# Last pairs: moments of the sum on VectorE, normalisation on ScalarE, rotation out in two parts, x loads ahead of stores; in the lead, states split ahead of the second gelu

## Chip, cores and metric

The kernel runs on one NeuronCore of a Trainium2 chip. The metric is device time in microseconds (us). Before the change the median of three runs is 583.57 us. In names of engines PE is TensorE, DVE is VectorE, ACT is ScalarE, POOL is GpSimd, and SP issues the DMA transfers.

## What is computed

For x of shape (4, 2048, 512), two complex state-space scans run over the sequence, one forward and one backward, each with 128 states; their outputs go through gelu and are added to x; the sum is normalised over its 512 columns, multiplied with a ternary weight, added again, and normalised once more.

```python
def _s5(x, ...):                       # once forward, once on the flipped x
    Bu = x.astype(jnp.complex64) @ B_bar.T
    _, xs = jax.lax.associative_scan(_bin_op, (La, Bu), axis=1)
    ys = jnp.real(xs @ C_tilde.T) + D * x
    return jax.nn.gelu(ys, approximate=False)

x = _layernorm(x + y_f + flip(y_b))    # mean and variance over 512, eps 1e-5
x = _layernorm(x + x @ (w_ternary * scale).T)
```

## The kernel before

The sequence of each of the 4 batch rows is cut into 4 chunks of 512 positions. A program of steps q = 0 to 41 is worked by all engines; each engine's instructions have a fixed order, and semaphores tie the engines together. In a step up to four things happen, each for another chunk:

- *u*: TensorE multiplies x with B (24 matmuls into `pu`, L338 to L348; x is split into a high and a low part, x_hi by ScalarE L516 and x_lo by GpSimd L744). VectorE turns the result by a table of phases (`rotate_in`, L926 to L934) into a register set `v`, or leaves it in PSUM where the scan follows at once.
- *scan* number n: VectorE runs two real scans (L954, from `v` in SBUF or from PSUM) and turns the states back (`rotate_out`: two products L962 and L963 with the table, then the two states L969 and L970). ScalarE splits the states, `states_high` (st_hi L522, and a carry L525), GpSimd makes the low part, `states_low` (st_lo L754).
- *y* of scan n, one step after the scan, in two halves e = 0 and 1: ScalarE seeds PSUM with D times x (`seeds`, L538, from x_b, which SP loads per scan, L290), TensorE adds 8 matmuls with st_hi (L368, L370) and then 4 with st_lo (L376), ScalarE applies gelu (L559), GpSimd adds the half to the sum g (L781). I write y(n,e), add(n,e) for these.
- *feed-forward* of a pair of 128-row tiles, from step LEAD = 10 on, one pair a step (pair = q - 10): ScalarE scales the sum into r (`scaled`, L572) and splits it (`high`, s_hi L577; `sum_low` on GpSimd, s_lo L768); TensorE transposes r by an identity matrix into PSUM (L396) and adds 16 matmuls for the two tiles (L406 with s_hi, L411 with s_lo). The moments of the sum before the product give the epsilon term: ScalarE makes two passes over each transposed tile (`sums`, Square L587 and Copy L589 with accumulators, then eps_term L593), and `feed_forward` waits for them (`summed_up`, L404). VectorE takes bn_stats of the product (L976), aggregates (L979), and forms the variance with three small instructions with two SBUF inputs (L986, L988, L991) and neg_mean (L989); GpSimd raises it to the power -0.5 (rstd L761) and makes shift (L763); the final pass res = rstd * tile + shift is ScalarE's up to step TAIL_AT = 31 (L602) and VectorE's from step 32 on (L998). SP stores each tile (L298).

Steps 0 to 9 are the lead (u, scan and y only), 10 to 31 have everything, 32 to 35 have no u (scans 29 to 31 in steps 32 to 34, y 28 to 31), and from ALONE = 36 to END = 41 only pairs are left. For the last pairs the PSUM of `pu` serves beside `pf` in a ring of three sets.

What sets the order around the change:

- ScalarE in a lead step: gelu(n,0), seeds(n,1), x_hi, gelu(n,1), states_high of the step's scan, seeds(n+1,0); in step 9 scaled and high of the first pair come right behind gelu(n,1). Its gelu(n,1) and states_high both wait for the whole of y(n); states_high also waits for the scan.
- GpSimd in a lead step: add(n,0), x_lo twice, add(n,1), states_low.
- VectorE in steps 32 on: scan and rotate_out, then final of the pair before, then result_stats of the step's pair.
- SP in step q: x_b of scan q, x_a, then the two stores of the pair, each waiting for its final. A load of x_b waits for the seeds of two scans earlier and, where that scan's gelu is added to x itself, for its add.
- GpSimd from step 32 on: add(n,0), s_lo of the next pair, st_lo, norm_factors, add(n,1).

Lines that the steps name: `rotate_out` and `result_stats` (VectorE), `sums`, `final`, `states_high` (ScalarE), `load_for_scan` and `store` (SP), `feed_forward` and `transposes` (TensorE).

## Time and profile before

| | us |
|---|---|
| median of three runs | 583.57 |
| lowest and highest run | 583.5 and 586.42 |
| the profiled execution | 585.45 |
| its span, first to last instruction | 583.4 |
| TensorE matmuls busy | 528.1 (91%) |
| VectorE, GpSimd, ScalarE busy | 459.8 (79%), 448.0 (77%), 409.9 (70%) |
| mean granted TensorE clock | 0.978 of 2.4 GHz |

The rows further down are of the profiled execution; its times count from the start of the span. A busy share is a mean over stages with different limits, so the waits and the order in time of each stage are what to read. A wait is put down to the engine whose semaphore came last.

### The profile page before, as it was taken

To read this page: it belongs to the slowest core of one execution; us is meant where nothing else is said; L and a number is where in the kernel's file an instruction comes from. 1 tells how busy PE (TensorE), PEld (TensorE's weight loads), DVE (VectorE), ACT (ScalarE), POOL (GpSimd) and SP (SyncE) were. 2 spreads that over 40 slices of the span, in tenths; PEclk is the share of its full clock that TensorE was granted. 3 is DMA by queue.
4 is the path that set the end of the run, shared out by engine and by line. 5 is a ranking of instruction groups with operands and counts; after the bars stand their busy time and mean duration, and the time that the engine had idled before them with its cause. 6 is when DMAs were issued, how large, how long until landed. Compare 5 with 4: busy or idle time off the path is not lost.

```text
span 583.4 us, 7107 instructions
## 1 busy us (share of the span) xinstructions
PE 528.1 (91%) x2316; PEld 420.0 (72%) x2316; DVE 459.8 (79%) x644; ACT 409.9 (70%) x706; POOL 448.0 (77%) x262
## 2 busy tenths in 40 slices
PE   3899999967999999999999999999999997887874
PEld 1677767646887888787887888778888775665752
DVE  8969899974679677998779777995799775964576
ACT  4645543518877888787878878778878778778671
POOL 7885885856888979697979888897869777978452
PEclk9989999977999999999999999999999999989899
DMA  6524323322441434252433433332432233231112
GB/s 218 214 74 144 133 102 126 116 101 73 144 145 46 172 131 157 73 181 108 150 140 144 146 124 124 136 122 99 156 108 109 108 109 108 94 122 42 68 72 108
DMA packets 20100, 70.71 MB, mean 121 GB/s; under 512 B 2400, under 2 KB 3424, under 8 KB 15712
## 3 DMA queue, kind: packets, MB, share of 16 engines
q1 hardware_dynamic: 20064, 70.27, 34.5%
q8 instruction: 18, 0.29, 0.2%
q14 instruction: 18, 0.15, 0.1%
HBM read 53.48 MB, written 16.78 MB: 120 GB/s over the span
## 4 chain that ended last, share of the span: by engine, by line
PE 58%; DVE 19%; POOL 11%; ACT 5%; issue 5%; DMA 1%; DVEq 0%; POOLq 0%; SPq 0%; ACTq 0%
PE py L376 8%; PE py L368 7%; PE py L370 7%; PE pu L348 7%; PE pu L338 7%; PE pu L343 7%; PE pf L411 6%; PE pf L406 6%; POOL rstd L761 3%; DVE stats L976 3%; PE pf L396 3%; POOL g L781 3%; DVE pu L954 3%; DVE mean_term L986 2%; POOL st_lo L754 2%
## 5 line engine op out<-in xcount | busy, mean ns | idle before, releaser
L368 PE MATMUL py<-st_hi,ct_hi 128*128 128x512 f32 x256 | 105.3, 411 | 9.8 <-ACT py L538 9.6
L559 ACT ACTIVATE g<-py 128x1024 f32<-128x1024 f32 x64 | 65.2, 1018 | 61.5 <-PE py L376 61.5
L781 POOL TENSOR_TENSOR g<-g,x_b 128x1024 f32<-128x1024 f32 x32 | 78.3, 2448 | 36.4 <-ACT g L559 36.4
L370 PE MATMUL py<-st_hi,ct_lo 128*128 128x512 f32 x256 | 102.7, 401 | 0.0
L768 POOL TENSOR_TENSOR s_lo<-g,s_hi 128x1024 fp32r<-128x1024 f32 x32 | 76.8, 2399 | 30.4 <-ACT s_hi L577 30.4
L781 POOL TENSOR_TENSOR g<-g 128x1024 f32<-128x1024 f32 x32 | 77.6, 2429 | 27.9 <-ACT g L559 27.9
L538 ACT ACTIVATE py<-x_b,d_sb 128x512 f32<-128x512 f32 x128 | 83.3, 682 | 9.3 <-DMA x_b<-x_dram 4.1
L926 DVE TENSOR_TENSOR prod<-pu,tab 128x1024 f32<-128x1024 f32 x32 | 39.2, 1225 | 62.6 <-PE pu L348 61.5
L338 PE MATMUL pu<-x_hi,bt_hi 128*128 128x512 f32 x256 | 82.9, 406 | 3.7 <-issue 2.7
L343 PE MATMUL pu<-x_hi,bt_lo 128*128 128x512 f32 x256 | 81.6, 400 | 3.7 <-DVE bt_lo L881 2.1
L348 PE MATMUL pu<-x_lo,bt_hi 128*128 128x512 f32 x256 | 81.3, 400 | 0.1
L754 POOL TENSOR_TENSOR st_lo<-st,st_hi 128x1024 fp32r<-128x1024 f32 x32 | 80.4, 2513 | 0.6 <-ACT st_hi L522 0.6
L376 PE MATMUL py<-st_lo,ct_hi 128*128 128x512 f32 x256 | 72.6, 406 | 8.5 <-POOL st_lo L754 8.5
L744 POOL TENSOR_TENSOR x_lo<-x_a,x_hi 128x1024 fp32r<-128x1024 f32 x30 | 72.0, 2404 | 2.7 <-ACT x_hi L516 2.7
L368 PEld LDWEIGHTS py<-st_hi,ct_hi 128*128 128x128 f32 x256 | 48.9, 191 | 24.2 <-issue 12.3
L376 PEld LDWEIGHTS py<-st_lo,ct_hi 128*128 128x128 f32 x256 | 49.1, 193 | 22.4 <-POOL st_lo L754 10.6
L338 PEld LDWEIGHTS pu<-x_hi,bt_hi 128*128 128x128 f32 x256 | 49.7, 195 | 16.2 <-issue 5.3
L343 PEld LDWEIGHTS pu<-x_hi,bt_lo 128*128 128x128 f32 x256 | 49.5, 194 | 15.8 <-DVE bt_lo L881 2.9
L522 ACT ACTIVATE st_hi<-st 128x1024 fp32r<-128x1024 f32 x32 | 33.9, 1058 | 37.1 <-PE py L376 33.7
L411 PE MATMUL pf<-wc,s_lo 128*128 128x512 f32 x208 | 57.1, 396 | 1.2 <-POOL s_lo L768 1.2
L406 PE MATMUL pf<-wc,s_hi 128*128 128x512 f32 x208 | 57.1, 396 | 0.7 <-ACT s_hi L577 0.7
L348 PEld LDWEIGHTS pu<-x_lo,bt_hi 128*128 128x128 f32 x256 | 49.0, 192 | 11.7 <-DVE x_lo L886 0.6
(129 smaller groups left out, 1026.2 us busy)
## 6 DMA issues: line engine op xcount, KB each, us to landing
x_b<-x_dram SPq DMA_DIRECT2D x32, 1024.0 KB, 5.0
x_a<-x_dram SPq DMA_DIRECT2D x32, 512.0 KB, 3.7
out_dram<-res SPq DMA_DIRECT2D x64, 256.0 KB, 2.1
g<-bt_dram SPq DMA_DIRECT2D x2, 512.0 KB, 5.7
g<-ct_dram SPq DMA_DIRECT2D x1, 1024.0 KB, 8.8
g<-wt_dram SPq DMA_DIRECT2D x1, 1024.0 KB, 7.7
par<-par_dram SPq DMA_DIRECT2D x1, 3.0 KB, 1.6
d_sb<-d_dram SPq DMA_DIRECT2D x1, 4.0 KB, 8.7
```

What stands on the lines that cost most here:

```text
L338: nc.tensor.matmul(pu[:, d, c, :], bt_hi[:, h, 2 * d + c, :], x_hi[:, h, :], start=(h == 0), stop=False)
L343: nc.tensor.matmul(pu[:, d, c, :], bt_lo[:, h, 2 * d + c, :], x_hi[:, h, :], start=False, stop=False)
L348: mm = nc.tensor.matmul(pu[:, d, c, :], bt_hi[:, h, 2 * d + c, :], x_lo[:, h, :], start=False, stop=(h == HB - 1))
L368: nc.tensor.matmul(py[:, k, :], ct_hi[:, 2 * d + c, P * h:P * h + P], st_hi[:, c, :], start=False, stop=False, skip_group_check=True)
L370: nc.tensor.matmul(py[:, k, :], ct_lo[:, 2 * d + c, P * h:P * h + P], st_hi[:, c, :], start=False, stop=False, skip_group_check=True)
L376: mm = nc.tensor.matmul(py[:, k, :], ct_hi[:, 2 * d + c, P * h:P * h + P], st_lo[:, c, :], start=False, stop=(c == 1), skip_group_check=True)
L406: nc.tensor.matmul(bank, s_hi[:, pair % 2, h, P * k:P * k + P], wc[:, h, :], start=False, stop=False, skip_group_check=True)
L411: mm = nc.tensor.matmul(bank, s_lo[:, pair % 2, h, P * k:P * k + P], wc[:, h, :], start=False, stop=(h == HB - 1), skip_group_check=True)
L538: nc.scalar.activation(py[:, k, :], x_b[:, n % 2, h, :], ACT.Identity, scale=d_sb[:, d, h:h + 1]).then_inc(seeded, 1)
L754: nc.gpsimd.tensor_tensor(st_lo[:, :, :], st[:, :, :], st_hi[:, :, :].bitcast(f32), ALU.subtract).then_inc(st_lo_ready, 1)
L768: nc.gpsimd.tensor_tensor(s_lo[:, pair % 2, :, :], g[:, G_SLOT[FEEDS[f][0:2]], :, W * e:W * e + W], s_hi[:, pair % 2, :, :].bitcast(f32), ...
L781: nc.gpsimd.tensor_tensor(total, total, other, ALU.add).then_inc(added, 1)
```

## The change

In steps 32 to 41 the moments of the sum are taken by VectorE (`sum_stats`: bn_stats and bn_aggr of the transposed tile, then r_var = variance * EPS + eps_2) instead of by ScalarE's `sums`; TensorE's feed_forward waits for the bn_stats (r_stats) of each tile. The variance is formed by `variance` from neg_mean and one single-element tensor_scalar for each tile. The final pass goes to ScalarE, one step later, and only the very last tile stays with VectorE. `rotate_out` is cut into `turn_out` (two products) and `states_out` (two states), with the bn_stats of the pair's first tile between them. From step 31 on SP loads x_b for the next step's scan, ahead of the step's stores. On ScalarE the states' split comes behind the seeds of the next y in steps 32 to 34. In the lead states_high comes ahead of gelu(n,1) on ScalarE, and states_low ahead of add(n,1) on GpSimd; scaled and high of the first pair come behind the last lead step. The steps 10 to 31 keep their order. New buffers: stats_r, mv_r, r_var; new semaphores: last_ready, r_stats, r_moments, r_term.

```diff
@@ SP: store, and the loop over steps
-                    sp.wait_ge(final_ready, 2 * pair + k + 1)
+                    if pair == PAIRS[END] and k == 1:
+                        sp.wait_ge(last_ready, 1)
+                    else:
+                        sp.wait_ge(final_ready, 2 * pair + k + 1)
...
-                if scan_of(q):
+                if scan_of(q) and q <= TAIL_AT:
                     load_for_scan(NUMBER[scan_of(q)])
+                if scan_of(q + 1) and q >= TAIL_AT:
+                    load_for_scan(NUMBER[scan_of(q + 1)])
@@ TensorE: feed_forward
-                pe.wait_ge(summed_up, 2 * pair + k + 1)
+                if pair > PAIRS[TAIL_AT]:
+                    pe.wait_ge(r_stats, 2 * (pair - PAIRS[TAIL_AT]) - 1 + k)
+                else:
+                    pe.wait_ge(summed_up, 2 * pair + k + 1)
@@ ScalarE: final, lead, and steps 10 on
-                for k in range(2):
+                for k in range(1 if pair == PAIRS[END] else 2):
...
+                if scan_of(q):
+                    states_high(NUMBER[scan_of(q)])
                 if n is not None:
                     gelu(n, 1)
-                if q == LEAD - 1:
-                    scaled(PAIRS[q + 1])
-                    high(PAIRS[q + 1])
-                if scan_of(q):
-                    states_high(NUMBER[scan_of(q)])
...
-            for q in range(LEAD, ALONE):
+            scaled(PAIRS[LEAD])
+            high(PAIRS[LEAD])
+            for q in range(LEAD, TAIL_AT + 1):
...
+            for q in range(TAIL_AT + 1, ALONE):
+                n = Y_OF[q]
+                gelu(n, 0)
+                seeds(n, 1)
+                if q > TAIL_AT + 1:
+                    final(PAIRS[q - 1])
+                scaled(PAIRS[q + 1])
+                high(PAIRS[q + 1])
                 gelu(n, 1)
                 if scan_of(q):
                     seeds(n + 1, 0)
-                if q <= TAIL_AT:
-                    final(PAIRS[q])
-                if q >= TAIL_AT:
-                    sums(PAIRS[q + 1])
-            for q in range(ALONE, END):
-                scaled(PAIRS[q + 1])
-                sums(PAIRS[q + 1])
-                high(PAIRS[q + 1])
+                    states_high(n + 1)
+            scaled(PAIRS[ALONE + 1])
+            for q in range(ALONE, END + 1):
+                if q < END:
+                    high(PAIRS[q + 1])
+                if q + 2 <= END:
+                    scaled(PAIRS[q + 2])
+                final(PAIRS[q - 1])
+            final(PAIRS[END])
@@ GpSimd: lead
+                if scan_of(q):
+                    states_low(NUMBER[scan_of(q)])
                 if n is not None:
                     add(n, 1)
-                if scan_of(q):
-                    states_low(NUMBER[scan_of(q)])
@@ VectorE
+            def sum_stats(pair):
+                late = pair - PAIRS[TAIL_AT] - 1
+                for k in range(2):
+                    dve.wait_ge(t_done, 2 * pair + k + 1)
+                    V.bn_stats(stats_r[:, k, :], feed_bank(pf, pu, pair, k)).then_inc(r_stats, 1)
+                for k in range(2):
+                    dve.wait_ge(r_stats, 2 * late + k + 1)
+                    op = V.bn_aggr(mv_r[:, k, :], stats_r[:, k, :])
+                op.then_inc(r_moments, 1)
+                dve.wait_ge(r_moments, late + 1)
+                V.tensor_scalar(r_var[:, pair % 2, :], mv_r[:, :, 1], EPS, eps_2[:, 0:1], ALU.mult, ALU.add)\
+                 .then_inc(r_term, 1)
...
+            def variance(pair):
...
+                V.tensor_scalar(neg_mean[:, :], mv[:, :, 0], -1.0, None, ALU.mult)
+                V.tensor_scalar(var[:, 0:1], mv[:, 0, 1:2], r_var[:, pair % 2, 0:1], None, ALU.add)
+                V.tensor_scalar(var[:, 1:2], mv[:, 1, 1:2], r_var[:, pair % 2, 1:2], None, ALU.add)\
+                 .then_inc(var_ready, 1)
...
-            for q in range(TAIL_AT + 1, END + 1):
+            for q in range(TAIL_AT + 1, ALONE):
+                sum_stats(PAIRS[q])
                 if scan_of(q):
                     scan(q)
-                    rotate_out(q)
-                if q > TAIL_AT + 1:
-                    final(PAIRS[q - 1])
-                result_stats(PAIRS[q])
-            final(PAIRS[END])
+                    turn_out(q)
+                tile_stats(PAIRS[q], 0)
+                if scan_of(q):
+                    states_out(q)
+                tile_stats(PAIRS[q], 1)
+                variance(PAIRS[q])
+            sum_stats(PAIRS[ALONE])
+            for q in range(ALONE, END + 1):
+                if q < END:
+                    sum_stats(PAIRS[q + 1])
+                tile_stats(PAIRS[q], 0)
+                tile_stats(PAIRS[q], 1)
+                variance(PAIRS[q])
+            final(PAIRS[END], 1)
```

## Rows read from the trace of the kernel before

**Rows 1.** Waits of PE, 15 to 135 us: total us, times, longest.
```profile
PE py L376 <- POOL st_lo L754: 6.9, 4, 4.4
PE pf L396 <- ACT r L572: 2.1, 1, 2.1
```

**Rows 2.** Waits of PE, 140 to 476 us.
```profile
PE pf L396 <- ACT res L602: 2.9, 6, 1.0
```

**Rows 3.** Waits of PE, 476 to 584 us.
```profile
PE py L368 <- ACT py L538: 8.1, 9, 4.5
PE pu L396 <- ACT r L572: 7.0, 3, 3.6
```

**Rows 4.** Timeline of PE (start, length, idle before); a window: busy by engine, then PEclk.
```profile
121.57 2.07 PE L376 MATMUL py<-st_lo,ct_hi 128*128 128x512 f32 x4 [4.36 <-POOL st_lo L754]
...
133.15 1.09 PE L396 MATMUL pf<-ident,r 128*128 128x128 f32 x8 [2.15 <-ACT r L572]
...
141.06 1.09 PE L406 MATMUL pf<-wc,s_hi 128*128 128x512 f32 x4
...
122.00:128.00 6.00, 6.00 (x16) 4.64 (x16) 5.88 (x6) 2.32 (x3) 2.99 (x1) 0.55 0.00 0
```

**Rows 5.** Timeline of ACT in step 8.
```profile
113.27 1.05 ACT L522 ACTIVATE st_hi<-st 128x1024 fp32r<-128x1024 f32 x1
```

**Rows 6.** Timeline of POOL in step 8.
```profile
118.26 3.26 POOL L754 TENSOR_TENSOR st_lo<-st,st_hi 128x1024 fp32r<-128x1024 f32 x1
```

**Rows 7.** Timeline of DVE in the lead.
```profile
42.40 0.21 DVE L897 TENSOR_SCALAR eps<-inv_scale 128x1 f32<-128x1 f32 x1
...
68.68 2.92 DVE L901 TENSOR_SCALAR g<-g,minus_half_scale 128x2048 f32<-128x2048 f32 x1
...
113.36 6.03 DVE L954 TENSOR_TENSOR_SCAN pu<-rho,carry,v 128x512 f32<-128x512 f32 x2
```

**Rows 8.** Timeline of DVE, POOL and ACT around step 32.
```profile
482.70 2.47 DVE L954 TENSOR_TENSOR_SCAN pu<-rho,carry,v 128x512 f32<-128x512 f32 x2
482.84 1.65 POOL L761 TENSOR_TENSOR rstd<-var,minus_half 128x2 f32<-128x2 f32 x1 [1.40 <-DVE var L991]
...
485.19 1.45 ACT L602 ACTIVATE res<-pf,shift,rstd 128x512 f32<-128x512 f32 x2 [0.88 <-POOL shift L763]
```

**Rows 9.** Timeline of PE, SP and ACT in steps 33 to 36.
```profile
497.24 0.47 PE L368 MATMUL py<-st_hi,ct_hi 128*128 128x512 f32 x1 [0.29 <-ACT py L538]
...
506.75 0.44 SPq L290 DMA_DIRECT2D x_b<-x_dram  x1
...
511.76 1.30 ACT L538 ACTIVATE py<-x_b,d_sb 128x512 f32<-128x512 f32 x2 [4.10 <-DMA x_b<-x_dram]
...
525.29 0.47 PE L368 MATMUL py<-st_hi,ct_hi 128*128 128x512 f32 x1 [0.29 <-ACT py L538]
...
539.73 1.36 PE L396 MATMUL pu<-ident,r 128*128 128x128 f32 x8 [3.58 <-ACT r L572]
```

**Rows 10.** Timeline of DVE and POOL in one of steps 36 to 41.
```profile
550.05 1.40 DVE L976 BATCH_NORM_STATS2 stats<-pu 128x6 f32<-128x512 f32 x2
551.44 2.36 POOL L768 TENSOR_TENSOR s_lo<-g,s_hi 128x1024 fp32r<-128x1024 f32 x1 [2.87 <-ACT s_hi L577]
551.70 2.11 DVE L986 SCALAR_TENSOR_TENSOR mean_term<-plain_sum 128x2 f32<-128x2 f32 x1
554.16 0.69 POOL L761 TENSOR_TENSOR rstd<-var,minus_half 128x2 f32<-128x2 f32 x1 [0.36 <-DVE var L991]
...
558.26 2.10 DVE L986 SCALAR_TENSOR_TENSOR mean_term<-plain_sum 128x2 f32<-128x2 f32 x1
```

**Rows 11.** Timeline of PE and DVE at the end.
```profile
574.57 1.10 PE L406 MATMUL pf<-wc,s_hi 128*128 128x512 f32 x4
575.51 1.09 PE L411 MATMUL pf<-wc,s_lo 128*128 128x512 f32 x4
...
579.32 1.53 DVE L998 TENSOR_SCALAR res<-pf,rstd,shift 128x512 f32<-128x512 f32 x2 [1.08 <-POOL shift L763]
```

More of the change, by code:

```diff
@@ L189, in build @@
         mv = sb("mv", [2, 2])
+        stats_r, mv_r, r_var = sb("stats_r", [2, 6]), sb("mv_r", [2, 2]), sb("r_var", [2, 2])
         mean_term = sb("mean_term", [2])
@@ L234, in build @@
         rstd_ready, shift_ready = sem("rstd_ready"), sem("shift_ready")
-        final_ready, primed = sem("final_ready"), sem("primed")
+        final_ready, last_ready, primed = sem("final_ready"), sem("last_ready"), sem("primed")
+        r_stats, r_moments, r_term = sem("r_stats"), sem("r_moments"), sem("r_term")
         stored = [sem(f"stored_{t}") for t in range(TB)]
@@ L640, in _ @@
                     x_high(splits(q), 0)
-                if q <= TAIL_AT:
-                    sums(PAIRS[q])
+                sums(PAIRS[q])
                 gelu(n, 0)
@@ L648, in _ @@
                 high(PAIRS[q + 1])
-                if scan_of(q):
-                    states_high(n + 1)
+                states_high(n + 1)
+                gelu(n, 1)
+                seeds(n + 1, 0)
+                final(PAIRS[q])
+            for q in range(TAIL_AT + 1, ALONE):
[6 more added lines that the diff above has]
+                high(PAIRS[q + 1])
                 gelu(n, 1)
@@ L955, in scan, with turn_out @@
                 op.then_inc(scanned, 1)
-            def rotate_out(q):
-                b, c, d = s = HALVES[q].scan
-                n = NUMBER[s]
+            def turn_out(q):
+                n = NUMBER[HALVES[q].scan]
+                d = HALVES[q].scan[2]
                 u = pu[:, scan_banks(q), :, :]
@@ L963, in rotate_out, with states_out @@
                 V.tensor_tensor(u, u, wide(d, 1), ALU.mult).then_inc(out_products, 1)
+            def states_out(q):
+                n = NUMBER[HALVES[q].scan]
+                u = pu[:, scan_banks(q), :, :]
                 dve.wait_ge(out_products, n + 1)
@@ L991, in result_stats @@
                 V.tensor_tensor(var[:, :], var_e[:, :], mean_term[:, :], ALU.add).then_inc(var_ready, 1)
-            def final(pair):
-                dve.wait_ge(shift_ready, pair + 1)
-                for k in range(2):
-                    tile = 2 * pair + k
-                    dve.wait_ge(stored[tile % TB], 16 * (tile // TB))
-                    V.tensor_scalar(res[:, tile % TB, :], feed_bank(pf, pu, pair, k), rstd[:, k:k + 1], shift[:, k:k + 1],
-                                    ALU.mult, ALU.add).then_inc(final_ready, 1)
+            def sum_stats(pair):
[10 more added lines that the diff above has]
+                 .then_inc(r_term, 1)
@@ new lines, in tile_stats @@
+            def tile_stats(pair, k):
+                dve.wait_ge(ff_done, 2 * pair + k + 1)
+                V.bn_stats(stats[:, k, :], feed_bank(pf, pu, pair, k)).then_inc(w_stats, 1)
+            def variance(pair):
+                for k in range(2):
+                    dve.wait_ge(w_stats, 2 * pair + k + 1)
+                    op = V.bn_aggr(mv[:, k, :], stats[:, k, :])
+                op.then_inc(w_moments, 1)
+                dve.wait_ge(w_moments, pair + 1)
+                dve.wait_ge(r_term, pair - PAIRS[TAIL_AT])
+                dve.wait_ge(shift_ready, pair)
+                V.tensor_scalar(neg_mean[:, :], mv[:, :, 0], -1.0, None, ALU.mult)
+                V.tensor_scalar(var[:, 0:1], mv[:, 0, 1:2], r_var[:, pair % 2, 0:1], None, ALU.add)
+                V.tensor_scalar(var[:, 1:2], mv[:, 1, 1:2], r_var[:, pair % 2, 1:2], None, ALU.add)\
+                 .then_inc(var_ready, 1)
@@ L1001, in _, with final @@
+            def final(pair, k):
+                tile = 2 * pair + k
+                dve.wait_ge(shift_ready, pair + 1)
+                dve.wait_ge(stored[tile % TB], 16 * (tile // TB))
+                V.tensor_scalar(res[:, tile % TB, :], feed_bank(pf, pu, pair, k), rstd[:, k:k + 1], shift[:, k:k + 1],
+                                ALU.mult, ALU.add).then_inc(last_ready, 1)
             tables_setup()
```

6 lines of the change are left out of this document (4 added, 2 removed).

## Prediction

> **What bounds the kernel now.** I read the waits of TensorE in three stretches, then the timelines of each stretch engine by engine. The middle (steps 10 to 31, some 140 to 476 us) is TensorE's own: it waits 2.9 us there [rows 2]. The change leaves that order as it is, so the middle should only move in time. What can be won lies at both ends. In the lead (steps 0 to 9) TensorE waits four times for st_lo, 6.9 us in all, and once for r [rows 1]. In the tail (32 to 41) it waits 8.1 us for seeds and 7.0 us for r [rows 3].
>
> The reader should see one more thing: VectorE and GpSimd take turns. The two scans at 113.36 took 6.03 us, the same pair in step 32 2.47 [rows 7, 8]; in between the slow pair GpSimd's st_lo took 3.26 instead of some 2.4 [rows 6]. Each scan waited for one GpSimd operation to end, and the next operation waited for the scan. At 551.70 a tiny VectorE instruction with two SBUF inputs lasts 2.11 us, until the s_lo beside it ends [rows 10]. In step 32 it is GpSimd that waits: its power took 1.65 us beside the scan, 0.69 elsewhere [rows 8, 10].
>
> **The lead: states split first.** In each step this swaps a gelu (about 1 us) with the state split (1.05 [rows 5]) on ScalarE, and an add with st_lo (2.36 each [rows 10]) on GpSimd. Where it bites is y(5,0): its state was split by 114.3, its st_lo done only at 121.5, behind an add [rows 5, 6]. TensorE idled 4.36 us and went on at a granted clock of 0.55, that is mostly at 1.2 GHz: four matmuls took 2.07 us against 1.09 [rows 4]. I moved every engine along the steps with the rows' durations. y(n,0) then ends earlier by
> - 1.1 us for n=1, where the wait for st_lo is gone;
> - 1.75 for n=2, and still 1.75 for n=3: VectorE delivers that state only at 84.5, so the split, now ahead of the gelu, waits for it;
> - 3.05 for n=4, again a wait for st_lo gone;
> - 7.4 for n=5: split 109.15, GpSimd free 111.75, one scan in between, st_lo 115.05, matmuls 115.1. TensorE waits 1.1 us instead of 4.36, and I keep its clock up.
>
> y(5,1) ends at 121.65 instead of 131.0 (133.15 less 2.15 [rows 4]). The step after gives some back: r of pair 0 now comes behind split, gelu and seeds: 121.7 + 1.0 + 1.1 + 1.3 + 1.14 = 126.25, where TensorE starts its transposes. It has idled 4.6 us by then; by the row with 4.36 I charge the low clock again, for 8 transposes and 12 matmuls until 132.2. Before, this half ended at 141.06 [rows 4]. **Lead: -8.8 us.** Bounds: -4 if VectorE, which comes only 1.3 to 2.2 us earlier over most of the lead, lets nothing through in the last two steps; -11 if the clock stays up. Who pays for the later add(n,1)? It frees x_b, so loads go out up to 3 us later (76.95 for n=3), land 5 us on [rows 9], and are wanted at 86.65: covered. Uncovered, the 4.10 us wait of [rows 9] is the price.
>
> **Steps 32 to 35.** Off ScalarE go the sums, four passes a step, at L602's 0.73 some 2.9 us; on it come the final's two, 1.45 [rows 8]. VectorE loses its final, 1.53 [rows 11], and gets two bn_stats, two aggregates (1.65 from the first to the instruction behind them [rows 10]) and r_var, about 1.75 a step, ahead of the scan; behind that are queued the rotation, the states, and so TensorE's next y. This moves the scans. In step 32 the pair ran at 482.70 beside the power [rows 8]; now r_var comes at 484.4 and the scans behind it, both beside 2.36 us operations, as the power is short again and st_lo starts at 483.85.
>
> Does r_var wait? It is a tensor_scalar, 128x2, SBUF to SBUF with one input; no row shows one beside a long GpSimd operation. Two rows bound it: L897 (128x1) took 0.21 beside x_lo, L901 (128x2048) waited out an operation, 2.92 [rows 7]. I let r_var and neg_mean (128x2) wait, as L901 does, the same instruction with more than one element, and the two single-element adds into var not, as L897. A gain is excluded, since r_var is new work. "Vector Engine (DVE) Microarchitecture Reference" (5.1, Performance modes) of the Trainium skill has two elements from SBUF run through both ports, and "SBUF — State Buffer" (Who interferes with whom) has such an instruction and GpSimd block each other fully. That rule speaks against this part of the change; no row here shows it at 128x2. By it the sum is the one below, without it rival 1's.
>
> With the waits: r_var 486.2, add to 488.6, scan one, add to 491.9, scan two to 493.0, first half of the rotation to 495.5, one bn_stats, states at 497.4, split 498.45, y(29,0) at 498.55. Before it began at 497.24 [rows 9]: 1.3 lost, and TensorE, idle for 3.7 us, drops its clock once more. The x_b of this step hangs on add(27,1) as before and is there (493.7).
>
> In step 33 the wait for x_b goes, 4.10 us: that load leaves ahead of the stores, at 492 instead of 506.75 [rows 9]. Late next is ScalarE: gelu, seeds, final, scaled, high, gelu, seeds, split; y(30,0) comes at 511.95 instead of 512.6. Step 34 is ScalarE's again, y(31,0) at 524.4 against 525.29. In step 35 r is no longer behind the sums, and the transposes of pair 27 start at 536.5 against 539.73 [rows 9]. **Steps 32 to 35: -3.2 us.** Bounds: -5.4 (rival 1), +1.4 (rival 2).
>
> **Steps 36 to 41.** Before, a step takes 6.56 us (551.70 to 558.26 [rows 10]), a chain of VectorE (stats, waiting for s_lo), GpSimd (power, shift) and VectorE (final, 1.53), with ScalarE's sums beside it. Now ScalarE has high, scaled and final, 3.5 us. TensorE needs 16 matmuls, groups of four 0.94 apart [rows 11], and 8 transposes, 0.95: 4.7. With r_var waiting, a loop is longer: s_lo ends, two bn_stats and aggregates 1.65, var 0.3, power and shift 1.1, next s_lo 2.36, then r_var may run: 5.5 with gaps. bn_stats reads PSUM and releases TensorE ahead of r_var, so TensorE is held by this loop alone. From 536.5: pair 26 done at 541.25, 27 at 546.0 (the loop not yet full), then three of 5.5 and a last one without transposes to 567.0, where it was 576.6 [rows 11]. 30.5 against 36.9: **-6.4 us**; at TensorE's 4.7 some 3 to 4 more.
>
> **The end.** The last two tiles go out on two engines at once, 0.75 instead of 1.53 [rows 11], and var is one instruction shorter: **-0.9 us**.
>
> **Sum.** -8.8 - 3.2 - 6.4 - 0.9 = -19.3. The profiled execution took 585.45 us, 583.4 of them its span: it would take 566.1. The median of the three runs, 583.57, is 1.9 below it; from there, 564.3.
>
> **Rivals.**
> 1. *The 128x2 instructions don't wait* (for: L897; against: L901). Then in step 32 the scans enter at 486.2, states 495.05, y(29,0) 496.85, y(30,0) 509.6, transposes of pair 27 at 534.3, and steps 36 to 41 run at TensorE's 4.7 us; last matmul 561.6. The tail gives 16.0 and all 24.8: 558.8 us. Chance 0.22.
> 2. *More collisions than I count.* neg_mean of step 32 and st_lo(29) come to the port within 0.1 us of each other. If neg_mean loses, the next r_var and a scan each fall behind one more add, and y(30,0) comes at 514.6 after 4.3 idle and at the low clock: +4.6. If half the lead's gain is lost to VectorE as well: +4.4. One of them gives 569, both 573. Chance 0.22.
> 3. *No change: VectorE becomes the cycle of steps 32 to 34*, r_var, neg_mean and both scans waiting each time: 1.75 + 2.4 + 6.0 + 2.4 + 0.6 + 1.3 + 1.0 + 2.7 = 18.2 a step, y(31,0) near 533.9, +8.6, which eats what steps 36 to 41 give, with at most 3 left from the lead: 580 to 583. For: 113.36 [rows 7]. Against: in step 33 the scans meet the short power again. Chance 0.06.
> 4. *Slower.* Same place, but the adds into var wait too, so that five long GpSimd operations a step each hold VectorE: 22.8 a step. y(31,0) comes at 546.4, +21; each of three steps starts at the low clock, +6; less 8.8 and 9.7: 592. It decides from some 20 us a step on. Against it: L897, and that GpSimd has hardly five such operations in a step. Chance 0.04.
>
> **Numbers.** My forecast, 564.3 us, has 0.46 (561 to 568 by itself). The range, 556 to 575, takes in rivals 1 and 2 and the lead's bounds and leaves 3 and 4 out. About 0.5% can be told from no change (580.7 to 586.5): faster 0.91, same 0.05, slower 0.04.
>
> **What would show it.** Right: L376 in the lead hardly waits for st_lo; the transposes of step 10 start near 126 after a wait for r of over 4 us; the middle is as long as before; no y waits for x_b; r_var lasts up to 2.4 us where s_lo runs; steps 36 to 41 take 5.5 us. If r_var shows 0.16 throughout and the steps take 4.7, rival 1 was right. Scans of 5 to 6 us in steps 33 and 34, with y behind VectorE's states, mean rival 2 or 3. I would be wrong altogether if TensorE's 2.9 us of waits in the middle grew.

## The result, and the profile after

| | before | after |
|---|---|---|
| median of the first comparison, us | 583.54 | 565.72 |
| lowest and highest run | 583.45 and 586.42 | 564.48 and 567.05 |
| ratio, 95% interval | | 0.9688 [0.9661, 0.9716] |
| the profiled execution, and its span | 585.45, 583.4 | 564.48, 562.7 |
| mean granted TensorE clock | 0.978 | 0.987 |

The kernel became 17.8 us faster; 564.3 was forecast. In a second comparison it took 565.62, ratio 0.969 [0.9666, 0.9714].

The two profiled executions differ by 20.7 us of span, and 1.9 of that isn't the change's: the setup, up to the end of y(0,1), took 55.06 us before and 53.17 after, with the same instructions. So all parts below are counted from the end of y(0,1) on. Lines have moved: L375, L377 and L383 are the matmuls of y, L403 the transposes, L773 st_lo, L787 s_lo, L800 the adds; L548 are the seeds, L973 the scans, L992 and L993 the two states, L532 their split (st_hi), L1031 r_var, L1047 neg_mean, L612 the final.

| stretch | before, us | after, us | measured | forecast |
|---|---|---|---|---|
| lead: end of y(0,1) to the first product with s_hi in step 10 | 86.00 | 77.10 | -8.90 | -8.8 |
| middle: from there to the transposes of step 32 | 340.12 | 340.22 | +0.10 | 0 |
| steps 32 to 35: to the transposes at the head of the last row | 58.55 | 56.29 | -2.26 | -3.2 |
| steps 36 to 41: to the last four matmuls | 35.78 | 28.35 | -7.43 | -6.4 |
| end: from there to the end of the span | 7.89 | 7.57 | -0.32 | -0.9 |
| sum | 528.34 | 509.53 | -18.81 | -19.3 |

**Lead.** Waits of TensorE in the profile after, 15 to 135 us (total, times, longest), where [rows 1] had 6.9 us in four waits for st_lo and 2.1 for r:

```profile
PE pf L403 <- ACT r L582: 4.6, 1, 4.6
...
PE py L383 <- POOL st_lo L773: 0.9, 1, 0.9
```

The timeline of TensorE after, the lines that answer to [rows 4] (start, length, idle before):

```profile
113.58 1.20 PE L383 MATMUL py<-st_lo,ct_hi 128*128 128x512 f32 x4 [0.95 <-POOL st_lo L773]
...
124.95 1.69 PE L403 MATMUL pf<-ident,r 128*128 128x128 f32 x8 [4.62 <-ACT r L582]
...
130.27 1.09 PE L416 MATMUL pf<-wc,s_hi 128*128 128x512 f32 x4
```

The wait of 4.36 us in the last lead step has shrunk to 0.95, and a new one of 4.62 for r stands behind it. The eight transposes behind that take 1.69 us against 1.09 before, and from there to the first product with s_hi (124.95 to 130.27 us) the granted clock is 0.68, that is partly 1.2 GHz.

Waits are only half of what the lead gave. In this stretch TensorE stood idle for 10.8 us before and for 6.4 after, 4.4 less. The other 4.5 us are matmuls that ran faster: the granted clock of the stretch was 0.92 before and is 0.98 after.

**Middle.** Waits of TensorE, 136 to 468 us, as in [rows 2]:

```profile
PE pf L403 <- ACT res L612: 2.8, 6, 1.0
```

**Steps 32 to 41.** Waits of TensorE, 465 to 563 us, against [rows 3]:

```profile
PE py L375 <- ACT st_hi L532: 5.8, 3, 3.0
PE py L375 <- ACT py L548: 2.6, 6, 1.6
PE pu L403 <- ACT r L582: 1.2, 1, 1.2
```

The 8.1 us of waits for seeds are 2.6 and the 7.0 for r are 1.2, but the split states now hold TensorE for 5.8. Why, the timelines of VectorE, GpSimd and ScalarE in step 32 show ([rows 8] of before):

```profile
473.52 1.98 DVE L1031 TENSOR_SCALAR r_var<-mv_r,eps 128x2 f32<-128x2 f32 x1
475.41 6.80 DVE L973 TENSOR_TENSOR_SCAN pu<-rho,carry,v 128x512 f32<-128x512 f32 x2
...
485.71 0.68 DVE L993 TENSOR_TENSOR st<-prod,pu 128x512 f32<-128x512 f32 x1
...
473.08 2.40 POOL L773 TENSOR_TENSOR st_lo<-st,st_hi 128x1024 fp32r<-128x1024 f32 x1
475.44 2.40 POOL L800 TENSOR_TENSOR g<-g,x_b 128x1024 f32<-128x1024 f32 x1
477.93 3.19 POOL L800 TENSOR_TENSOR g<-g 128x1024 f32<-128x1024 f32 x1
...
483.89 1.30 ACT L548 ACTIVATE py<-x_b,d_sb 128x512 f32<-128x512 f32 x2 [0.94 <-DMA x_b<-x_dram]
486.48 1.06 ACT L532 ACTIVATE st_hi<-st 128x1024 fp32r<-128x1024 f32 x1 [1.29 <-DVE st L993]
```

The scans of steps 33 and 34 (VectorE):

```profile
489.93 2.48 DVE L973 TENSOR_TENSOR_SCAN pu<-rho,carry,v 128x512 f32<-128x512 f32 x2
...
503.54 2.47 DVE L973 TENSOR_TENSOR_SCAN pu<-rho,carry,v 128x512 f32<-128x512 f32 x2
```

In step 32 r_var has two elements and lasts until st_lo ends at 475.48. Then the scans and the two adds go in turn: the pair takes 6.80 us where it took 2.47 beside the power. The states are ready at 486.39, TensorE has waited 3.03 us, and its next matmul takes 0.80 us where the others of this kind take 0.50. In steps 33 and 34 the scans meet the short power, as before in [rows 8]. TensorE's lines of these steps (start of y(29,0), y(30,0), y(31,0), and of the last row):

```profile
487.59 0.80 PE L375 MATMUL py<-st_hi,ct_hi 128*128 128x512 f32 x1 [3.03 <-ACT st_hi L532]
...
501.19 0.50 PE L375 MATMUL py<-st_hi,ct_hi 128*128 128x512 f32 x1 [1.40 <-ACT st_hi L532]
...
514.07 0.50 PE L375 MATMUL py<-st_hi,ct_hi 128*128 128x512 f32 x1 [1.40 <-ACT st_hi L532]
...
526.78 1.09 PE L403 MATMUL pu<-ident,r 128*128 128x128 f32 x8 [1.24 <-ACT r L582]
```

Timelines of VectorE, GpSimd and TensorE in steps 36 to 41, against [rows 10]:

```profile
539.13 1.28 DVE L1025 BATCH_NORM_STATS2 stats_r<-pu 128x6 f32<-128x512 f32 x2
...
540.67 1.95 DVE L1031 TENSOR_SCALAR r_var<-mv_r,eps 128x2 f32<-128x2 f32 x1
...
545.92 1.96 DVE L1031 TENSOR_SCALAR r_var<-mv_r,eps 128x2 f32<-128x2 f32 x1
...
540.21 2.38 POOL L787 TENSOR_TENSOR s_lo<-g,s_hi 128x1024 fp32r<-128x1024 f32 x1
...
545.46 2.39 POOL L787 TENSOR_TENSOR s_lo<-g,s_hi 128x1024 fp32r<-128x1024 f32 x1
...
541.88 1.06 PE L403 MATMUL pu<-ident,r 128*128 128x128 f32 x8 [0.45 <-ACT res L612]
```

r_var again ends with s_lo (542.62 and 542.59), and the distance from one to the next is 5.25 us where it was 6.56. TensorE meets this loop through the final: the transposes wait 0.45 us for res, which stands behind shift and so behind r_var. The end (VectorE and ScalarE), against [rows 11]:

```profile
558.70 0.78 ACT L612 ACTIVATE res<-pf,shift,rstd 128x512 f32<-128x512 f32 x1 [1.18 <-POOL shift L782]
558.70 0.81 DVE L1056 TENSOR_SCALAR res<-pf,rstd,shift 128x512 f32<-128x512 f32 x1 [1.08 <-POOL shift L782]
```

### The profile page after: what moved, and what is told of

The parts are those of the page before. It is cut to its first block, busy times and chain, and to the rows that moved or that the text cites. A ratio compares the mean times of both kernels' runs of the same rounds, so it can differ in the third digit from the quotient of the medians.

```text
span 562.7 us, 7038 instructions
## 1 busy us (share of the span) xinstructions
PE 521.2 (93%) x2316; PEld 415.5 (74%) x2316; DVE 467.3 (83%) x665; ACT 398.2 (71%) x635; POOL 447.6 (80%) x262
## 3 DMA queue, kind: packets, MB, share of 16 engines
q1 hardware_dynamic: 20064, 70.27, 35.8%
## 4 chain that ended last, share of the span: by engine, by line
PE 61%; DVE 19%; POOL 9%; ACT 6%; issue 4%; DMA 0%; POOLq 0%; ACTq 0%; DVEq 0%
PE py L383 8%; PE py L375 8%; PE py L377 8%; PE pu L355 7%; PE pu L350 7%; PE pu L345 7%; PE pf L421 6%; PE pf L416 6%; PE pf L403 3%; DVE pu L973 3%; POOL rstd L780 2%; POOL st_lo L773 2%; DVE r_var L1031 2%; ACT res L612 1%; ACT g L569 1%
## 5 line engine op out<-in xcount | busy, mean ns | idle before, releaser
L375 PE MATMUL py<-st_hi,ct_hi 128*128 128x512 f32 x256 | 105.5, 412 | 9.3 <-ACT st_hi L532 5.8
L377 PE MATMUL py<-st_hi,ct_lo 128*128 128x512 f32 x256 | 102.4, 400 | 0.0
L800 POOL TENSOR_TENSOR g<-g 128x1024 f32<-128x1024 f32 x32 | 80.6, 2523 | 24.3 <-ACT g L569 24.2
L800 POOL TENSOR_TENSOR g<-g,x_b 128x1024 f32<-128x1024 f32 x32 | 78.9, 2465 | 20.9 <-ACT g L569 20.9
L773 POOL TENSOR_TENSOR st_lo<-st,st_hi 128x1024 fp32r<-128x1024 f32 x32 | 79.5, 2485 | 13.7 <-ACT st_hi L532 13.7
L787 POOL TENSOR_TENSOR s_lo<-g,s_hi 128x1024 fp32r<-128x1024 f32 x32 | 77.5, 2421 | 15.2 <-ACT s_hi L587 15.2
L548 ACT ACTIVATE py<-x_b,d_sb 128x512 f32<-128x512 f32 x128 | 83.4, 683 | 6.7 <-DMA x_b<-x_dram 0.9
L345 PE MATMUL pu<-x_hi,bt_hi 128*128 128x512 f32 x256 | 81.4, 400 | 1.0 <-ACT x_hi L526 0.7
L383 PE MATMUL py<-st_lo,ct_hi 128*128 128x512 f32 x256 | 70.4, 396 | 1.9 <-POOL st_lo L773 1.9
L532 ACT ACTIVATE st_hi<-st 128x1024 fp32r<-128x1024 f32 x32 | 33.9, 1060 | 50.1 <-PE py L383 44.2
L375 PEld LDWEIGHTS py<-st_hi,ct_hi 128*128 128x128 f32 x256 | 49.1, 192 | 23.7 <-issue 6.9
L383 PEld LDWEIGHTS py<-st_lo,ct_hi 128*128 128x128 f32 x256 | 47.7, 187 | 15.0 <-POOL st_lo L773 3.6
```

What stands on the lines that cost most here:

```text
L345: nc.tensor.matmul(pu[:, d, c, :], bt_hi[:, h, 2 * d + c, :], x_hi[:, h, :], start=(h == 0), stop=False)
L375: nc.tensor.matmul(py[:, k, :], ct_hi[:, 2 * d + c, P * h:P * h + P], st_hi[:, c, :], start=False, stop=False, skip_group_check=True)
L377: nc.tensor.matmul(py[:, k, :], ct_lo[:, 2 * d + c, P * h:P * h + P], st_hi[:, c, :], start=False, stop=False, skip_group_check=True)
L383: mm = nc.tensor.matmul(py[:, k, :], ct_hi[:, 2 * d + c, P * h:P * h + P], st_lo[:, c, :], start=False, stop=(c == 1), skip_group_check=True)
L548: nc.scalar.activation(py[:, k, :], x_b[:, n % 2, h, :], ACT.Identity, scale=d_sb[:, d, h:h + 1]).then_inc(seeded, 1)
L773: nc.gpsimd.tensor_tensor(st_lo[:, :, :], st[:, :, :], st_hi[:, :, :].bitcast(f32), ALU.subtract).then_inc(st_lo_ready, 1)
```

## Experiments

Comparisons ran on several chips, and before's median stood between 583.55 and 585.39 us, so kernels are compared by their ratios to before. 0.001 is 0.58 us.

| kernel | median, us | ratio, 95% interval |
|---|---|---|
| the change | 565.62 | 0.9690 [0.9666, 0.9714] |
| lead alone | 576.51 | 0.9881 [0.9861, 0.9900] |
| tail alone | 572.90 | 0.9817 [0.9792, 0.9841] |
| single elements | 563.91 | 0.9654 [0.9630, 0.9679] |
| rotation whole | 569.98 | 0.9744 [0.9715, 0.9772] |
| single elements, rotation whole | 562.90 | 0.9637 [0.9611, 0.9662] |
| loads behind stores | 574.24 | 0.9832 [0.9808, 0.9856] |
| scan first | 565.46 | 0.9686 [0.9662, 0.9710] |
| first pair early | 561.68 | 0.9628 [0.9607, 0.9650] |
| first pair early, single elements | 559.78 | 0.9591 [0.9571, 0.9610] |
| the same, x_b of scan 29 in x_a | 560.14 | 0.9574 [0.9545, 0.9604] |
| the same, load of scan 31 mended | 557.37 | 0.9539 [0.9514, 0.9564] |

**The change once more**, beside the first experiments.

> The changed kernel once more, as the yardstick for the three kernels beside it on the same chip. Every theory: about 565.7 us, steps 36 to 41 at 5.26 us each, r_var lasting 1.6 to 2.0 us where s_lo or st_lo runs.

565.62 us. From the end of y(0,1) its span is 509.97 us, 0.4 more than in the first profile; the stretches agree within 0.4 us.

**Do the lead and the tail add up?** The kernel before, with the lead's moves only (states_high, states_low, and r and s_hi of the first pair behind the whole lead):

```diff
+                if scan_of(q):
+                    states_high(NUMBER[scan_of(q)])
                 if n is not None:
                     gelu(n, 1)
-                if q == LEAD - 1:
-                    scaled(PAIRS[q + 1])
-                    high(PAIRS[q + 1])
-                if scan_of(q):
-                    states_high(NUMBER[scan_of(q)])
...
+            scaled(PAIRS[LEAD])
+            high(PAIRS[LEAD])
...
@@ GpSimd
+                if scan_of(q):
+                    states_low(NUMBER[scan_of(q)])
                 if n is not None:
                     add(n, 1)
-                if scan_of(q):
-                    states_low(NUMBER[scan_of(q)])
```

> Only the lead's part of the change: in steps 0 to 9 ScalarE splits the states ahead of the second gelu and GpSimd makes st_lo ahead of the add; steps 10 to 41 are the kernel before's. Theory: the two parts are independent, as 22 steps that TensorE sets lie between them, and the lead is worth what the two traces show between the setup and the first half of step 10, 8.7 us: from 583.5 to about 574.8, with the transposes of step 10 behind one wait for r of some 4.6 us. Rival: VectorE or the first pair's wait holds most of it in a run that isn't beside the tail's changes, -4 us: 579.5.

And the changed kernel with these moves taken back:

```diff
@@ ScalarE, lead
+                if n is not None:
+                    gelu(n, 1)
+                if q == LEAD - 1:
+                    scaled(PAIRS[q + 1])
+                    high(PAIRS[q + 1])
                 if scan_of(q):
                     states_high(NUMBER[scan_of(q)])
-                if n is not None:
-                    gelu(n, 1)
...
-            scaled(PAIRS[LEAD])
-            high(PAIRS[LEAD])
...
@@ GpSimd, lead
+                if n is not None:
+                    add(n, 1)
                 if scan_of(q):
                     states_low(NUMBER[scan_of(q)])
-                if n is not None:
-                    add(n, 1)
```

> Only the tail's part: the lead keeps the order of the kernel before, steps 32 to 41 are the changed ones. Theory: -2.2 us in steps 32 to 35, -7.4 in steps 36 to 41, some -0.3 at the end, together about -10: 573.5 us, and with the lead's 8.7 this adds up to the whole change (565.6). Rival: the parts are not additive, since the throttle answers to what TensorE did earlier or since the loads of x_b stand otherwise: under 571 or above 576.5.

Lead alone: -7.0 us by the medians. Tail alone: -10.7. Together -17.7, and the whole change beside the first experiments -18.0: they add up, and neither rival came. The lead alone fell 1.7 us short of its theory. In its profiled execution (577.66 us, the longest of its five) that lies in TensorE's matmuls: behind the same wait for r more of step 10 ran at the low clock (the stretch of the lead takes 78.2 us, not 77.1), and steps 36 to 41 take 37.1 us where the kernel before has 35.8, with slower matmuls behind the same waits; four products that took 1.10 us there take 1.91:

```profile
125.48 1.97 PE L396 MATMUL pf<-ident,r 128*128 128x128 f32 x8 [4.62 <-ACT r L572]
...
565.92 1.91 PE L406 MATMUL pf<-wc,s_hi 128*128 128x512 f32 x4
```

**Does a 128x2 instruction wait for GpSimd?** This decides between forecast and rival 1.

```diff
-                V.tensor_scalar(r_var[:, pair % 2, :], mv_r[:, :, 1], EPS, eps_2[:, 0:1], ALU.mult, ALU.add)
+                for k in range(2):
+                    op = V.tensor_scalar(r_var[:, pair % 2, k:k + 1], mv_r[:, k, 1:2], EPS, eps_2[:, 0:1],
+                                         ALU.mult, ALU.add)
...
-                V.tensor_scalar(neg_mean[:, :], mv[:, :, 0], -1.0, None, ALU.mult)
+                for k in range(2):
+                    V.tensor_scalar(neg_mean[:, k:k + 1], mv[:, k, 0:1], -1.0, None, ALU.mult)
```

> r_var and neg_mean of steps 32 to 41 are written as two 128x1 instructions each instead of one 128x2. Theory (the 128x2 form waits for GpSimd's operation, the 128x1 form does not, and that wait is the loop of steps 36 to 41): each piece takes 0.2 us, steps 36 to 41 fall from 5.26 to about 4.7 us (TensorE's own), 2.5 to 3 us less there, and up to 2 us less in step 32, since the scan comes sooner: 561 to 563 us. Rival (r_var only looks long, or its wait lies beside other work): 565.7 us, no change, or 0.5 us more for two more instructions a step.

563.91 us, 1.7 less. Timelines of VectorE, TensorE, GpSimd and ScalarE with single elements:

```profile
540.35 2.41 POOL L787 TENSOR_TENSOR s_lo<-g,s_hi 128x1024 fp32r<-128x1024 f32 x1
540.81 0.34 DVE L1032 TENSOR_SCALAR r_var<-mv_r,eps 128x1 f32<-128x1 f32 x2
...
537.75 1.04 PE L403 MATMUL pu<-ident,r 128*128 128x128 f32 x8
542.35 1.03 PE L403 MATMUL pu<-ident,r 128*128 128x128 f32 x8
...
477.24 3.33 POOL L800 TENSOR_TENSOR g<-g,x_b 128x1024 f32<-128x1024 f32 x1
...
486.53 1.30 ACT L548 ACTIVATE py<-x_b,d_sb 128x512 f32<-128x512 f32 x2 [1.78 <-DMA x_b<-x_dram]
```

Beside a running s_lo two single-element r_var take 0.34 us together where one 128x2 took 1.95, and steps 36 to 41 take 4.61 us each, TensorE's own time with no wait ahead of the transposes. neg_mean hadn't waited in these steps (0.17 us in the changed kernel), so it is the wait of r_var's 128x2 form that set the 5.26: shown. That two elements wait agrees with the two sections of the Trainium skill that the prediction names ("Vector Engine (DVE) Microarchitecture Reference", 5.1 Performance modes: two elements from SBUF go through both ports; "SBUF — State Buffer", Who interferes with whom: such an instruction and GpSimd block each other).

That stretch gave 2.5 us (25.89 instead of 28.35). Steps 32 to 35, which rival 1 had at -5.4, stayed at 56.18, that is -2.4. The scans came sooner, and so add(27,1) was drawn out to 3.33 us; the load of x_b that waits for it came later, and seeds(29,0) waited 1.78 us with st_hi behind them.

**What does the cut in the rotation do?** The changed kernel with it taken back:

```diff
                 if scan_of(q):
                     scan(q)
-                    turn_out(q)
+                    rotate_out(q)
                 tile_stats(PAIRS[q], 0)
-                if scan_of(q):
-                    states_out(q)
                 tile_stats(PAIRS[q], 1)
```

> The changed kernel, but in steps 32 to 34 the rotation out isn't cut in two: products and states follow each other, and both bn_stats of the product come behind them. Theory: the states come one bn_stats (0.69 us, 0.60 between starts) earlier; in step 32 st_hi waits for them, so y(29,0) gains 0.6 us; in steps 33 and 34 ScalarE sets y and nothing changes: 565.0 us, no more than the scatter. Rival: the first bn_stats between the parts releases PSUM that TensorE waits for, or st_hi is late in all three steps: 567 or 563.8.

Neither: 0.9744, that is 3.2 us slower than the change by the ratios, and 5.2 by the traces' steps 32 to 35 (61.45 against 56.29). Timelines of VectorE, GpSimd and TensorE:

```profile
487.30 2.17 DVE L1047 TENSOR_SCALAR neg_mean<-mv 128x2 f32<-128x2 f32 x1
...
487.07 2.37 POOL L773 TENSOR_TENSOR st_lo<-st,st_hi 128x1024 fp32r<-128x1024 f32 x1 [2.75 <-ACT st_hi L532]
...
502.90 2.18 DVE L1047 TENSOR_SCALAR neg_mean<-mv 128x2 f32<-128x2 f32 x1
...
502.64 0.51 PE L375 MATMUL py<-st_hi,ct_hi 128*128 128x512 f32 x1 [3.19 <-ACT st_hi L532]
...
518.27 0.80 PE L375 MATMUL py<-st_hi,ct_hi 128*128 128x512 f32 x1 [4.16 <-ACT st_hi L532]
```

The states come 0.6 us earlier, so st_lo does too, at 487.07; neg_mean follows at 487.30 and waits until 489.47. In the changed kernel neg_mean ran at 487.25 and took 0.17, as st_lo began at 487.62. This is the collision of rival 2, which the forecast placed within 0.1 us; the cut in the rotation is what keeps it away. "SBUF — State Buffer" (Who interferes with whom) of the Trainium skill says that the order of issue decides which of the two blocks; the trace agrees: neg_mean 0.37 us ahead of st_lo took 0.17 us, 0.23 us behind it 2.17.

But it isn't one collision, as rival 2 has it. Behind the late neg_mean come the next r_var and the scans, which now meet the long adds and take 4.7 us instead of 2.5; so the states are late, st_lo comes 0.23 us ahead of neg_mean again in step 33 (502.90), and once more in step 34 (518.52, 2.16 us). VectorE has become the cycle of these steps, 15.6 us from one neg_mean to the next: that is the picture of rival 3, at a shorter step than its 18.2. Counted from the transposes of step 32, y(30,0) starts 1.5 us later than in the changed kernel and y(31,0) 4.3.

If that is the cut's whole use, it should be worth nothing where neg_mean can't lose. Both edits together:

> The changed kernel with r_var and neg_mean as two 128x1 instructions each and with the rotation out in one piece. Theory: the cut of the rotation paid some 3 us because it lets neg_mean (128x2) start ahead of st_lo, beside which it would take 2.17 us; with single elements it can't lose, and the cut is worth nothing or costs one bn_stats (0.6 us): 563 to 564.5 us, a ratio of 0.965 to 0.967. Rival: the cut pays because its first bn_stats gives TensorE its PSUM back earlier, or for another reason: 567, 0.9715.

0.9637 against 0.9654 with the cut: nothing lost. Its VectorE line (st_lo begins at 489.48):

```profile
487.38 0.21 DVE L1050 TENSOR_SCALAR neg_mean<-mv 128x1 f32<-128x1 f32 x2
```

neg_mean is 2.1 us ahead of st_lo here, and 1.3 us ahead in steps 33 and 34, so as one 128x2 it wouldn't have lost either. The run shows that the cut is worth nothing where neg_mean comes first; whether r_var's shorter form alone brings that about was not run.

**What are the loads ahead of the stores worth?** SP's order of before, in the changed kernel:

```diff
-                if scan_of(q) and q <= TAIL_AT:
+                if scan_of(q):
                     load_for_scan(NUMBER[scan_of(q)])
-                if scan_of(q + 1) and q >= TAIL_AT:
-                    load_for_scan(NUMBER[scan_of(q + 1)])
```

> Only SP's order is put back: x_b of a step's scan is loaded in that step, behind the stores of the step before; all else is the changed kernel. Theory: the load for y(30,0) leaves near 496 instead of 479.3 us and lands near 501.3, while the seeds want it at 498.9: y(30,0) comes 2.4 to 3 us later, 568 to 569 us. Rival: it is covered, since ScalarE and GpSimd are late there anyway: 565.7 us.

574.24 us, 8.6 slower than the change, three times what was expected. ScalarE's and TensorE's timelines:

```profile
502.94 1.30 ACT L546 ACTIVATE py<-x_b,d_sb 128x512 f32<-128x512 f32 x2 [3.76 <-DMA x_b<-x_dram]
519.55 1.30 ACT L546 ACTIVATE py<-x_b,d_sb 128x512 f32<-128x512 f32 x2 [3.09 <-DMA x_b<-x_dram]
...
505.27 0.80 PE L373 MATMUL py<-st_hi,ct_hi 128*128 128x512 f32 x1 [5.06 <-ACT st_hi L530]
...
521.88 0.80 PE L373 MATMUL py<-st_hi,ct_hi 128*128 128x512 f32 x1 [4.40 <-ACT st_hi L530]
```

With the final a step later on ScalarE, both the load of scan 30 and that of scan 31 stand behind stores that come late, two steps are hit and not one, and both start at the low clock. Without this part the tail would keep some 2 of its 10.7 us. No run takes the moments' move and the final's move apart, so how the rest of the tail's gain is shared between them isn't shown.

**Is the scan better ahead of the sum's moments?** Then it meets the power, as before.

```diff
             for q in range(TAIL_AT + 1, ALONE):
+                if scan_of(q):
+                    scan(q)
                 sum_stats(PAIRS[q])
                 if scan_of(q):
-                    scan(q)
                     turn_out(q)
```

> In steps 32 to 34 VectorE runs the scan ahead of sum_stats, all else is the changed kernel. Theory (the scan pair of step 32 took 6.80 us since it alternates with GpSimd's long operations, and beside the short power it takes 2.47): states of step 32 come some 4 us sooner, y(29,0) is then held by x_b alone and begins near 485.5 instead of 487.6, TensorE's clock stays up there: 2 to 3.5 us less, 562 to 564 us. Rival: the later bn_stats hold TensorE's feed-forward, or the later steps swallow the gain, since ScalarE sets them: 565.7 us or up to 2 us more.

565.46 us, no change. The scans of step 32 take 2.47 us again, but now GpSimd waits. Timelines of GpSimd and TensorE:

```profile
472.50 1.65 POOL L780 TENSOR_TENSOR rstd<-var,minus_half 128x2 f32<-128x2 f32 x1 [1.43 <-DVE var L1018]
...
477.18 1.19 PE L383 MATMUL py<-st_lo,ct_hi 128*128 128x512 f32 x4 [1.60 <-POOL st_lo L773]
```

The low half of y(28,0) starts 1.60 us late: the wait went to the other engine. Counted from the transposes of step 32, the states of step 32 are ready 4.6 us sooner than in the changed kernel, but seeds(29,0), behind the later y(28,0) and its load of x_b, run 1.2 us later, and y(29,0) gains 0.1 us.

**Is the wait for r in step 10 the price of the new order?** r and s_hi of the first pair, made where ScalarE stands idle in step 9:

```diff
+                if q == LEAD - 1:
+                    scaled(PAIRS[LEAD])
+                    high(PAIRS[LEAD])
                 if scan_of(q):
                     states_high(NUMBER[scan_of(q)])
...
-            scaled(PAIRS[LEAD])
-            high(PAIRS[LEAD])
```

> The changed kernel, but ScalarE makes r and s_hi of the first pair in step 9, right behind its x_hi and seeds and ahead of states_high, where it stands idle for about 3 us (117.3 to 120.4), instead of behind the whole lead. Theory: the 4.6 us for which TensorE waits for r ahead of step 10's transposes, and the low clock behind it, are the price of the order that the change chose; with r early the transposes start right behind y(5,1), near 120.5, and the clock stays up: -4 to -5 us, 561 to 562. Rival: the wait moves to the next thing that ScalarE or VectorE delivers late (seeds or st_hi of y(6,0)): 0 to -2 us, 563.7 to 565.7.

561.68 us, 3.9 less by the medians and 3.6 by the ratios: just under the theory, with some of the rival's mechanism in it. TensorE's timeline:

```profile
121.92 1.04 PE L403 MATMUL pf<-ident,r 128*128 128x128 f32 x8
125.11 0.47 PE L375 MATMUL py<-st_hi,ct_hi 128*128 128x512 f32 x1 [2.15 <-ACT py L548]
...
130.38 1.20 PE L421 MATMUL pf<-wc,s_lo 128*128 128x512 f32 x4 [1.29 <-POOL s_lo L788]
...
486.81 0.50 PE L375 MATMUL py<-st_hi,ct_hi 128*128 128x512 f32 x1 [3.05 <-ACT st_hi L532]
```

The transposes follow y(5,1) without a wait and at full clock. Part of the 4.62 comes back as 2.15 for the seeds of y(6,0) and 1.29 for s_lo, so the trace of the lead and the middle shows -2.5 us. Another 0.7 lies in steps 32 to 35: y(29,0) waits 3.05 us, as in the changed kernel, but the clock holds this time. With the single elements as well:

> Both repairs: r and s_hi of the first pair early, and r_var and neg_mean as two instructions of one element each (128x1) in place of one of 128x2. Theory: they lie at two ends of the kernel and add up: 1.7 us measured for the single elements and 4 to 5 for the early pair, about 559.5 us. Rival: the early pair gives nothing (563.9), or the middle takes it back.

559.78 us: the two add up.

**What holds step 32 then?** With single elements it was the load of x_b that waits for add(27,1). x_a has been read for the last time by then:

```diff
+        def x_of(n):
+            return x_a[:, :, :] if n == X_A_FOR else x_b[:, n % 2, :, :]
...
-                    if opens(SCANNED[n - 2]):
+                    if n == X_A_FOR:
+                        sp.wait_ge(x_lo_ready, 2 * NB * NK)
+                    elif n == X_A_FOR + 2:
                         sp.wait_ge(added, 2 * (n - 1))
-                sp.dma_start(x_b[:, n % 2, :, :], x_d[NK * b + c]).then_inc(xb_loaded[n % 2], 16)
+                    elif opens(SCANNED[n - 2]):
+                        sp.wait_ge(added, 2 * (n - 1))
+                sp.dma_start(x_of(n), x_d[NK * b + c]).then_inc(xb_loaded[n % 2], 16)
...
```

X_A_FOR is 29; the seeds and the add of that scan read x_of(n) too.

> The kernel with both repairs (first pair early, single elements), and x_b of scan 29 is loaded into x_a, which nothing reads any more by then, so that this load waits for the last x_lo instead of for add(27,1), which a scan had drawn out to 3.31 us. Theory: in step 32 what held TensorE was this load, seeds(29,0) waited 1.73 us for it and st_hi stands behind them; with x there, st_hi follows the states (done at 482.9 there) and y(29,0) comes some 1.9 us earlier: from 559.8 to 557.9 us. Rival: VectorE's two scans of step 33 or ScalarE's row of work set the next steps anyway, and the wait moves to y(30,0): 559.8.

No gain clear of the scatter: 0.9574 against 0.9591, and in the trace steps 32 to 35 take 56.8 us against 55.0. y(29,0) and y(30,0) came 1.6 us earlier after the transposes of step 32, but the edit let the load of scan 31 wait for add(29,1). ScalarE's line in this run:

```profile
510.70 1.30 ACT L556 ACTIVATE py<-x_b,d_sb 128x512 f32<-128x512 f32 x2 [2.54 <-DMA x_b<-x_dram]
```

With that wait cut to add(27,1):

```diff
                     elif n == X_A_FOR + 2:
-                        sp.wait_ge(added, 2 * (n - 1))
+                        sp.wait_ge(added, 2 * (n - 3))
```

> As the run with x_b of scan 29 in x_a, but the load of scan 31 waits for add(27,1) alone, whose buffer it takes, and no longer for add(29,1); in that run it left at 504.79 us instead of some 492, and seeds(31,0) waited 2.54 us for it. Theory: y(29,0) and y(30,0) keep their 1.6 us and y(31,0) keeps it as well, as ScalarE's row of work then sets it: 558.0 to 558.3 us by a before of 583.5, a ratio near 0.9565. Rival: y(31,0) is held by the states of step 34, whose scan collides as well: no gain over 559.8 (0.959).

557.37 us, 0.9539, the fastest of all: 8.8 us less than the change by the ratios, and 3.0 less than without this edit (1.6 by the traces). TensorE's line of y(29,0):

```profile
482.86 0.50 PE L383 MATMUL py<-st_hi,ct_hi 128*128 128x512 f32 x1 [0.81 <-ACT st_hi L540]
```

Its wait is down to 0.81 us, steps 32 to 35 take 53.34 us, 5.2 under before. That is what rival 1 had for them (5.4): it needed the load out of the way as well, and in this run the matmuls of y(29,0), y(30,0) and y(31,0) all ran at the full clock.

## Why the prediction was right, point by point

**The lead** was right in its steps, and in its sum by two misses that cancel. y(n,0) ends earlier by 1.06, 1.81, 1.80, 2.88 and 6.95 us for n = 1 to 5 (forecast 1.1, 1.75, 1.75, 3.05, 7.4). With the setup's 1.9 us added back, the low part of y(5,0) starts at 115.5 (forecast 115.1), the transposes of step 10 at 126.8 (126.25) after 4.62 us of idling (4.6), the half ends at 132.2 (132.2). So the transposes start 0.6 us later than forecast, since y(5) gained less, and the charge for the low clock was 0.6 us too high: from the transposes to the end of the half it took 5.3 us and not 5.95, as the last matmuls were back at the full clock. That the charge hangs on the wait for r is shown by the run with the first pair early.

**The middle** moved in time only: +0.10 us.

**Steps 32 to 35**: the waits came where the steps put them. Counted from the transposes of step 32, r_var ends after 5.0 us (forecast 5.0), the scans after 11.7 (11.8), the states after 15.9 (16.2), y(29,0) starts after 17.1 (17.4), y(30,0) after 30.7 (30.8), y(31,0) after 43.6 (43.2). The low clock behind the wait in step 32 came as forecast; the wait was 3.0 us, not 3.7. The transposes at the head of the last row start after 56.3, not 55.3: 0.4 us of that was there at y(31,0), 0.6 is the last term. r isn't behind the sums any more, but there is one r, and ScalarE may write it only when TensorE has transposed the one before; it waited 1.07 us for that (r at 525.58, transposes from 524.51), which the forecast left out. One sentence was wrong and cost nothing here: x_b of step 32 was not "there", seeds(29,0) waited 0.94 us for it, but st_hi stood behind the states anyway. In the kernels with single elements that same load became the bound.

**Steps 36 to 41**: the loop was the right one, r_var behind s_lo; that TensorE meets it through the final's res the forecast didn't say. A round of it takes 5.26 us and not 5.5. Power and shift take 0.92 instead of the 1.1 charged, and the gaps less. Over the row that is 1.0 us more than forecast.

**The end** gave 0.32 us instead of 0.9. The two finals do run side by side, but from their end to the end of the span it now takes 3.2 us instead of 2.55. That both stores now leave together, where the first used to leave ahead, would fit; no run tells.

**The sum** is -18.8 in the traces and -17.8 by the medians; the forecast's -19.3 is off by half a microsecond in the first, with errors of +1.0, -1.0 and +0.6 in it. That the tail's sum comes so close is luck: the first two cancel.

**The rivals.** Rival 1 fell: the 128x2 form waits. Its condition, made true, gave 563.9 and not its 558.8, for the most part since it left out the load of x_b. Rival 2's collision was real and 0.4 us away. Its price, 4.6, comes near the 5.2 of the trace with the rotation whole, but by luck: it laid all of it on y(30,0), with 4.3 us of idling and the low clock; there y(30,0) waited 3.19 us, kept the full clock and came 1.5 us later, and most of the price came with the next collisions. So once the cut is gone rival 3's cycle is there, which the forecast gave 0.06; with the cut it is not: the scans of steps 33 and 34 met the short power and took 2.5 us. Rival 4's condition was not seen: the adds into var took 0.2 us.

## What to carry to other kernels

Where VectorE and GpSimd share the work, write tiny two-element tensor_scalars as single-element ones, as here r_var, and check on the trace, instruction by instruction, which of the two begins first: a few tenths of a microsecond decide between 0.2 and 2.2 us, and the loser passes the wait on to loads and buffers. When a final pass moves to another engine or a step later, everything queued behind its store moves with it; here the loads had to be taken out of that queue, or most of the tail's gain was gone. And a wait that the new order creates (r behind the whole lead) is worth a look of its own: making r in an idle gap of ScalarE a few instructions earlier gave 3.6 us.
